# Both fc products split into fp32r halves behind the square; the first row halved by VectorE; bias rows last

### Which function is being tuned?

```python
h = jnp.maximum(_layernorm(x), 0.0)              # x is [16, 512, 128]
x0 = h
h = einsum('bnd,ed->bne', h, fc_in_w) + fc_in_b
alph = sigmoid(alpha_train)[:, None]
w_eff = w * clip(d, 0, 1) @ w.T
dt = 1 / 8
for _ in range(8):
    ax = einsum('nm,bmd->bnd', adj, h)           # adj is [512, 512]
    h = h + dt * (alph * 0.5 * (ax - h) + h @ w_eff - h + x0)
return x + h
```

### What was edited?

- Both `fr` products stand behind the square and are made of fp32r halves (three matmuls); ScalarE makes the high parts of fc and of the powers of R, VectorE the low ones.
- VectorE makes the high part of the first row block ahead of its low part; ScalarE sums that row later, in a pass of its own.
- `b_power_rows` stands behind `first_s`, in another bank; the factors `b_scaled` are made by VectorE instead of GpSimd. GpSimd's odd terms start once the normalization of batch 0 is done.
- VectorE adds the terms of C in another order, six more of them behind `z_low(0)`.
- Semaphores of the normalization count tiles, the first row's low-part matmuls run in the other order, and the banks of the first step are rotated by one.

```diff
-FR_READ = (11, 21)
+FR_READ = (11, 15)
...
-        ps_step = [[ps_acc[2], ps_acc[3], ps_st[0], ps_st[1]], [ps_tp[0], ps_tp[1], ps_acc[0], ps_acc[1]]]
+        ps_step = [[ps_st[1], ps_acc[2], ps_acc[3], ps_st[0]], [ps_tp[0], ps_tp[1], ps_acc[0], ps_acc[1]]]
-        ps_b = ps_tp[0]
+        ps_b = ps_st[1]
# GpSimd
-            pool.wait_ge(binomials_set, 1)
-            pool.wait_ge(b_powers_set, GIANT)
-            nc.gpsimd.tensor_tensor(b_scaled[:], b_powers[:]...to_broadcast([P, 2, GIANT]),
-                                    binomials[:], ALU.mult).then_inc(b_scaled_set, 1)
-
             pool.wait_ge(R_set, 4)
+            pool.wait_ge(normed_sets[0], T)
# ScalarE
+            def first_row_sums():
+                act.wait_ge(N_ready[0], 1)
+                act.wait_ge(row_in, 16)
+                nc.scalar.activation(B[:, 0], N0_sb[:, T - 1:].rearrange("p t d -> p (t d)"), ACT.Copy,
+                                     accum_out=u_col[:, 0:1]).then_inc(u0_set, 1)
+            def r_high(half):
+                act.wait_ge(R_set, 4)
+                nc.scalar.activation(R_hi[:, half * GIANT:(half + 1) * GIANT], R[:, 1 + half * GIANT:1 + (half + 1) * GIANT],
+                                     ACT.Copy).then_inc(R_hi_set, 1)
...
-            n_high(0)
             act.wait_ge(R_done, 4)
             nc.scalar.activation(R[:, 5:9, :], ps_tp[1][:], ACT.Copy).then_inc(R_set, 1)
-            for k in range(1, T):
+            act.wait_ge(fc_in, 16)
+            nc.scalar.activation(fc_hi[:], fc_sb, ACT.Copy).then_inc(fc_hi_set, 1)
+            r_high(0)
+            for k in range(1, T - 1):
                 mt_high(k)
                 n_high(k)
+            r_high(1)
+            mt_high(T - 1)
+            n_high(T - 1)
+            first_row_sums()
...
             x0T_whole(0)
-            b_rows_whole()
             x0T_whole(1)
             x0_high(1)
+            b_rows_whole()
# TensorE
             def fr(n):
-                if n:
-                    pe.wait_ge(R_set, 4)
-                else:
-                    pe.wait_ge(fc_in, 16)
-                nc.tensor.matmul(ps_fr[n][:], fc_sb, R[:, 1 + 4 * n:5 + 4 * n, :], start=True, stop=True).then_inc(FR_done, 1)
+                pe.wait_ge(fc_lo_set, 1)
+                pe.wait_ge(R_lo_set, n + 1)
+                half = slice(n * GIANT, (n + 1) * GIANT)
+                product(ps_fr[n][:], (fc_hi[:], fc_lo[:]), (R_hi[:, half], R_lo[:, half]), True, True).then_inc(FR_done, 1)
...
             powers_of_r(3, 4, 1, 4)
-            fr(0)
             for k in range(T - 1):
                 l2_high_part(k)
                 l2_low_parts(k)
             l2_high_part(T - 1)
             for m in range(T):
                 l2_last(m)
+            fr(0)
             transpose_x0(0)
             fr(1)
-            b_power_rows()
             transpose_x0(1)
             first_s(0)
             first_s(1)
+            b_power_rows()
# VectorE
-            add_c(in_turn(r_terms(0, 1, 2), r_terms(2, 1, 2), r_terms(4, 1, 2), r_terms(6, 1)))
+            add_c(r_terms(0, 1) + r_terms(2, 1) + r_terms(4, 1))
+            dve.wait_ge(N_ready[0], 1)
+            dve.wait_ge(row_in, 16)
+            nc.vector.tensor_scalar(N_hi[:, 0], N0_sb[:, T - 1:].rearrange("p t d -> p (t d)"), 1.0, None,
+                                    ALU.mult).then_inc(N0_hi_set, 1)
+            n_low(0)
             dve.wait_ge(gate_set, 1)
             mt_low(0)
-            n_low(0)
-            dve.wait_ge(R_set, 4)
-            add_fr(0)
+            add_c(r_terms(0, 2) + r_terms(2, 2) + r_terms(4, 2) + r_terms(6, 1))
             mt_low(1)
             n_low(1)
+            dve.wait_ge(fc_hi_set, 1)
+            lo_part(fc_lo[:], fc_sb, fc_hi[:]).then_inc(fc_lo_set, 1)
+            r_low(0)
             mt_low(2)
             n_low(2)
...
             normalize(0)
+            r_low(1)
+            add_fr(0)
             b_times_r(1, GIANT)
-            add_c(in_turn(r_terms(0, 3, 4), r_terms(2, 3, 4), r_terms(4, 3)) + r_terms(0, 5))
             add_fr(1)
+            dve.wait_ge(binomials_set, 1)
+            dve.wait_ge(b_powers_set, GIANT)
+            nc.vector.tensor_tensor(b_scaled[:], b_powers[:]...to_broadcast([P, 2, GIANT]),
+                                    binomials[:], ALU.mult).then_inc(b_scaled_set, 1)
...
-            add_c(r_terms(2, 5) + r_terms(0, 6, 7))
+            add_c(in_turn(r_terms(0, 3, 4, 5, 6, 7), r_terms(2, 3, 4, 5), r_terms(4, 3)))
```

More of the change, by code:

```diff
@@ L116, in build @@
         R = sb("R", [P, STEPS + 1, P])
+        R_hi, R_lo = pair("R", [P, STEPS, P])
+        fc_hi, fc_lo = pair("fc", [P, P])
         C = sb("C", [P, 2, GIANT, P])
@@ L166, in build @@
         d_set, wTd_set, R_done, R_set, FR_done = (sem(n) for n in ("d_set", "wTd_set", "R_done", "R_set", "FR_done"))
+        fc_hi_set, fc_lo_set, R_hi_set, R_lo_set = (sem(n) for n in ("fc_hi_set", "fc_lo_set", "R_hi_set", "R_lo_set"))
+        N0_hi_set, u0_set = sem("N0_hi_set"), sem("u0_set")
         odd_chain, odd_set, odd_added, eps_set = sem("odd_chain"), sem("odd_set"), sem("odd_added"), sem("eps_set")
@@ L264, in _ @@
                                         ALU.mult).then_inc(b_ungated_set, 1)
-            pool.wait_ge(binomials_set, 1)
-            pool.wait_ge(b_powers_set, GIANT)
-            nc.gpsimd.tensor_tensor(b_scaled[:], b_powers[:].rearrange("p (o i) -> p o i", o=1).to_broadcast([P, 2, GIANT]),
-                                    binomials[:], ALU.mult).then_inc(b_scaled_set, 1)
             pool.wait_ge(R_set, 4)
+            pool.wait_ge(normed_sets[0], T)
             for k in ODD:
@@ L301, in n_high @@
             def n_high(k):
[L303 to L306, removed]
-                else:
[L308 to L311, removed]
+                act.wait_ge(column_copied, 1)
+                act.wait_ge(N_ready[k], 1)
+                nc.scalar.activation(N_hi[:, k], N_sb[:, k - 1], ACT.Copy, accum_out=u_col[:, k:k + 1]).then_inc(N_hi_set, 1)
+            def first_row_sums():
[7 more added lines that the diff above has]
+                                     ACT.Copy).then_inc(R_hi_set, 1)
             def mt_high(k):
@@ L319, in x0_high @@
             def x0_high(b):
-                act.wait_ge(normed_sets[b], 1)
+                act.wait_ge(normed_sets[b], T)
                 nc.scalar.activation(x0_hi[:, b], normed[:, b], ACT.Relu).then_inc(x0_hi_set, 1)
@@ L375, in _ @@
                     act.wait_ge(rstd_set, 1)
-                ins = nc.scalar.activation(normed[:, 1, t, :], centered[:, t, :], ACT.Copy, scale=rstd[:, T + t:T + t + 1])
-            ins.then_inc(normed1_set, 1)
+                nc.scalar.activation(normed[:, 1, t, :], centered[:, t, :], ACT.Copy,
+                                     scale=rstd[:, T + t:T + t + 1]).then_inc(normed1_set, 1)
             x0_high(0)
             x0T_whole(0)
-            b_rows_whole()
             x0T_whole(1)
             x0_high(1)
+            b_rows_whole()
             l2_high(0)
@@ L393, in _ @@
             act.wait_ge(G_set, 16)
+            act.wait_ge(u0_set, 1)
             def ungate_g(t):
@@ L447, in l2_high_part @@
                 pe.wait_ge(MT_hi_set, k + 1)
-                pe.wait_ge(N_hi_set, k + 1)
+                if k:
+                    pe.wait_ge(N_hi_set, k)
+                else:
+                    pe.wait_ge(N0_hi_set, 1)
                 for m in range(T):
@@ L452, in l2_low_parts, with by_mt_low, by_n_low @@
             def l2_low_parts(k):
[L453 to L458, removed]
+                def by_mt_low():
+                    pe.wait_ge(MT_lo_set, k + 1)
+                    for m in range(T):
+                        nc.tensor.matmul(ps_acc[m][:], N_hi[:, k, m * P:(m + 1) * P], MT_lo[:, k, :], start=False, stop=False)
+                def by_n_low():
+                    pe.wait_ge(N_lo_set, k + 1)
+                    for m in range(T):
+                        nc.tensor.matmul(ps_acc[m][:], N_lo[:, k, m * P:(m + 1) * P], MT_hi[:, k, :], start=False, stop=False)
+                if k:
+                    by_mt_low()
+                    by_n_low()
+                else:
+                    by_n_low()
+                    by_mt_low()
             def l2_last(m):
@@ L467, in transpose_x0 @@
             def transpose_x0(b):
-                pe.wait_ge(normed_sets[b], 1)
                 if b == 0:
@@ L471, in transpose_x0 @@
                 for t in range(T):
+                    pe.wait_ge(normed_sets[b], t + 1)
                     ins = nc.tensor.transpose(ps_x0T[b][:, t * P:(t + 1) * P], normed[:, b, t, :], ident[:])
@@ L490, in first_s @@
                 pe.wait_ge(C_chain, FR_READ[b])
-                if b == 0:
-                    pe.wait_ge(b_rowsT_set, 1)
                 for t in range(T):
@@ L499, in b_power_rows @@
                 pe.wait_ge(b_scaled_set, 1)
-                pe.wait_ge(C_chain, FR_READ[0])
+                pe.wait_ge(x0T_set, NB)
```

(38 more changed lines are left out.)

### Where does the old version spend its time?

The page is one execution under the profiler, slowest core; times in us unless marked ns, Lnnn a source line. Parts: engine busy times, 40 slices in busy tenths (PEclk is TensorE's granted clock), DMA queues, the critical chain, the costliest instruction groups (busy, mean ns, idle before and its releaser), DMA issues.

```text
span 66.4 us, 1141 instructions; the slowest of 8 cores (65.6 to 66.4 us)
## 1 busy us (share of the span) xinstructions
PE 62.8 (95%) x392; PEld 54.5 (82%) x392; DVE 47.3 (71%) x130; ACT 29.3 (44%) x62; POOL 23.5 (35%) x60
## 2 busy tenths in 40 slices
PE   5999999999999999999999999999999999999930
PEld 5977568888884898889998888888999999999920
DVE  0176799999897779999599549977755922860650
ACT  5583898077663789949860002202012600630000
POOL 4460182690018888879500004637240000000000
PEclk9999999999999999999999999999999999999999
DMA  0869999400000007500000000000000000000052
GB/s 0 151 97 268 304 312 339 112 0 0 0 5 5 2 10 131 185 0 5 0 10 0 0 0 0 0 0 0 0 0 0 0 0 10 0 0 0 31 203 83
DMA packets 2754, 3.75 MB, mean 57 GB/s; under 512 B 308, under 2 KB 1852, under 8 KB 2748
## 3 DMA queue, kind: packets, MB, share of 16 engines
q1 hardware_dynamic: 2748, 3.68, 20.5%
HBM read 3.15 MB, written 0.53 MB: 55 GB/s over the span
## 4 chain that ended last, share of the span: by engine, by line
PE 94%; DVE 1%; issue 0%
PE ps_acc L414 10%; PE ps_acc L415 10%; PE ps_acc L416 10%; PE ps_tp L414 6%; PE ps_tp L415 6%; PE ps_tp L416 6%; PE ps_acc L450 5%; PE ps_acc L420 5%; PE ps_st L415 4%; PE ps_st L416 4%; PE ps_st L414 4%; PE ps_acc L455 4%; PE ps_acc L458 4%; PE ps_tp L425 4%; PE ps_tp L494 3%; PE ps_tp L434 3%
## 5 line engine op out<-in xcount | busy, mean ns | idle before, releaser
L346 ACT ACTIVATE S_hi<-S 128x256 fp32r<-128x256 f32 x12 | 5.0, 418 | 19.6 <-DVE S L698 19.6
L415 PE MATMUL ps_acc<-S_lo,L2T_hi 128*128 128x256 f32 x32 | 9.0, 281 | 0.0
L416 PE MATMUL ps_acc<-S_hi,L2T_lo 128*128 128x256 f32 x32 | 9.0, 281 | 0.0
L414 PE MATMUL ps_acc<-S_hi,L2T_hi 128*128 128x256 f32 x32 | 9.0, 281 | 0.0
L605 DVE TENSOR_TENSOR S_lo<-S,S_hi 128x256 fp32r<-128x256 f32 (+1 forms) x14 | 6.7, 476 | 0.5 <-ACT S_hi L346 0.5
L416 PEld LDWEIGHTS ps_acc<-S_hi,L2T_lo 128*128 128x128 f32 x32 | 6.1, 191 | 0.0
L414 PEld LDWEIGHTS ps_acc<-S_hi,L2T_hi 128*128 128x128 f32 x32 | 6.0, 189 | 0.1
L415 PEld LDWEIGHTS ps_acc<-S_lo,L2T_hi 128*128 128x128 f32 x32 | 6.0, 188 | 0.0
L283 POOL TENSOR_SCALAR gated_q<-q,gate 128x256 f32<-128x256 f32 x4 | 1.9, 478 | 11.2 <-DVE q L688 11.2
L246 POOL TENSOR_TENSOR odd<-odd,odd_term 128x128 f32<-128x128 f32 x9 | 5.0, 557 | 0.7
L420 PE MATMUL ps_acc<-const-bfloat16-1.0 128*128 128x128 bf16 x36 | 4.3, 300 | 0.8 <-PEq L875 0.8
(11 more groups left out here) (157 smaller groups left out, 177.0 us busy)
## 6 DMA issues: line engine op xcount, KB each, us to landing
NT_sb<-adjT_rows SPq DMA_DIRECT2D x3, 256.0 KB, 5.6
N_sb<-adj_rows SPq DMA_DIRECT2D x3, 192.0 KB, 5.8
xs<-x_rows SPq DMA_DIRECT2D x2, 256.0 KB, 6.3
G<-b_kept SPq DMA_DIRECT2D x1, 512.0 KB, 4.7
out<-y SPq DMA_DIRECT2D x4, 128.0 KB, 1.9
N_sb<-adj_column SPq DMA_DIRECT2D x1, 256.0 KB, 4.3
N_sb<-adj_row SPq DMA_DIRECT2D x1, 192.0 KB, 4.3
cols<-columns SPq DMA_DIRECT2D x1, 67.0 KB, 2.2
```

Source lines behind the costliest of these rows:

```text
L346: nc.scalar.activation(S_hi[(s + 1) % 2][:, t], S[:, t], ACT.Copy).then_inc(S_hi_set, 1)
L414: nc.tensor.matmul(o, a[0], b[0], start=start, stop=False)
L415: nc.tensor.matmul(o, a[0], b[1], start=False, stop=False)
L416: return nc.tensor.matmul(o, a[1], b[0], start=False, stop=stop)
```

### What were the times without the change?

| | us |
|---|---|
| median of 3 runs | 68.20 (68.19 to 68.51) |
| profiled execution, time | 68.15 |
| its span, slowest core | 66.4 (cores 65.6 to 66.4) |
| TensorE busy | 62.8 (95%) |
| VectorE busy | 47.3 (71%) |
| ScalarE busy | 29.3 (44%) |
| GpSimd busy | 23.5 (35%) |

### Faster or slower?

The kernel needs nearly the same time, 0.45% more.

| | before | changed |
|---|---|---|
| median, us | 68.25 (20 runs) | 68.50 (20 runs) |
| ratio | | 1.0045, 95% interval 1.0025 to 1.0066 |
| profiled execution, time | 68.15 | 68.36 |
| its span, slowest core (all cores) | 66.4 (65.6 to 66.4) | 66.6 (66.0 to 66.6) |
| TensorE / VectorE / ScalarE busy | 62.8 / 47.3 / 29.3 | 62.1 / 50.6 / 30.7 |

The change made the kernel slower by 0.45%, 0.3 us. The forecast was 0.25 us faster.

A forecast was written before the change was run, and what follows sets the result against it. TensorE was taken to bound the kernel, without idle time from 8.6 to 29.7 us. Sum: 0.9 - 0.2 - 0.15 - 0.3 = 0.25 us faster, 67.95 us; range 67.3 to 68.7.

The forecast's parts named there:

- The early start of the square: Ahead of the square: row on VectorE and product moved away, start near 8.0 instead of 8.9; 0.9 us gained.
- The second row block: In the square: ScalarE's longer queue puts N's high part at 10.9 where TensorE wants it at 10.7; 0.2 us lost.
- The last row block: In the square: no loss in the sum; low parts another 0.6 us late would make TensorE wait, giving 68.6 us.
- the way to the other side: VectorE queue: low parts of the last row block or of R another 0.6 us late would give 68.6 us.
- TensorE's own extra work behind the square: Behind the square: both fc products, 0.69 us added, 0.26 saved, some 0.3 of gaps gone; 0.15 us lost.
- The wait for VectorE's terms: Behind the square, before the second fc-weight product: VectorE's terms end at 22.5 against TensorE's 22.2; 0.3 us lost.
- Later bias rows, six more terms of C during the first step and the later arrival of G: First step: G about 2 us later, low part of C at 33.6, before the step ends at 35; neither should bind.

### Why was the prediction wrong?

The main cause of the measured result is the row of work that VectorE has to do before TensorE may start the second half of the first state (`first_s`), and the new place of the first fc product makes it long. TensorE writes that half to the PSUM bank in which the second fc product stands, so VectorE must have read the product into its terms of C first. Four terms of C from the first product, four bias products and four terms from the second stand there in one row, 2.8 us in all, and no term can begin before the first product is done. In the changed kernel that row ran from 20.35 to 23.12 us, and TensorE, free at 22.60, started at 23.27. Two variants with less behind the first product bring the time down from the 68.50 us of the full change. With the first product, as one fp32 matmul, and its terms put back ahead of the square, the kernel took 67.62 us. With the product left behind the square, the low halves of fc and R left out (the second of the two fp32r parts that stand for an fp32 operand) and the bias products made while VectorE waits for it, it took 67.59 us. The form of the products and the halves alone don't explain this: with both products as fp32 matmuls in the new place and no halves at all it took 68.22 us. Whether another PSUM bank for the products or for this half would remove the wait was not tried.

The measured time lies in the stated range, but it moved the other way. Point by point, from the profiled executions:

- The early start of the square was forecast as 0.9 us gained. It was 0.85. The reading was right: the first four matmuls had been held by the fc product and by the row's high part.
- The second row block was forecast to lose 0.2, as ScalarE's queue is longer. It lost 0.20.
- The last row block had no term in the sum; a late low part there was named only as the way to the other side. It lost 0.45 on the slowest core. It was taken to need another 0.6 us of lateness, but the low part of the last rows ended at 17.67 where TensorE wanted it at 17.41. VectorE had the low halves of fc and of R's first powers (0.28 and 0.68 us) ahead of it, and three of its low parts in the middle blocks took 0.94 to 0.97 us instead of 0.68 to 0.74, while GpSimd worked beside them. Without the low halves this wait was gone on five of the eight cores.
- TensorE's own extra work behind the square was forecast as 0.15. What is left for it is 0.24: 1.09 us more between the square and `make_z`, the stage behind the first state (5.42 against 4.33), less 0.85 of waiting.
- The wait for VectorE's terms was forecast as 0.3 and was 0.85: 0.67 until the second half of the first state starts, and 0.17 to 0.18 as its matmuls are spread afterwards. This is the step that failed, in the prediction's words that "VectorE ... gets eight fc terms, four bias products and a low part ... I put the end of its terms at 22.5". They ended at 23.12. The work was listed rightly, but 22.5 doesn't follow from it. In the kernel before, the normalization ended at 18.60; 0.9 later, with a low part of 0.68 and twelve operations at 0.26 behind it, the terms end at 23.3, 0.8 us later than the sum had. The trace of the changed kernel agrees with these prices: the low part of R ended at 20.20, the first term started at 20.35, and the twelve took 2.8, with one bias product at 0.53 instead of 0.28. That TensorE's matmuls are spread behind a wait had no price at all.
- The prediction counted this wait from VectorE's queue alone. The row has a second limit, the end of the first product, and in the changed kernel both come at almost the same time (20.20 and 20.35), so that taking one away leaves the other. Without the low halves, 1.6 us less on VectorE, the kernel took 68.30 us, 0.39% above the one before: VectorE stood idle for 1.52 us until the first product was done. Only with the halves out and the bias products moved into that idle time did the time fall, to 67.59 us (0.59% below); moving them with the halves in place gave 68.29 us, not to be told from the kernel before.
- Later bias rows, six more terms of C during the first step and the later arrival of G were forecast to cost nothing. That held: the first step began 5.6 us after the start of `make_z` in both, and the stage with the products of C behind it took 11.15 in both, though the first low part of C ended at 34.9 and not at 33.6.

The terms as measured add up: -0.85 + 0.20 + 0.45 + 0.24 + 0.85 = 0.89 us, and `make_z` begins 0.92 later, counted from the last product of powers of R (18.00 against 17.08; 0.90 on the mean of the cores). The measured time rose by 0.3 only. Two things lie between. That product itself comes earlier in the changed kernel, at 6.77 against 7.00 us of the span on the mean of the cores, so the first step begins only 0.69 later (30.33 against 29.64); why was not traced. And the time is that of the slowest core, while the cores of the kernel before lie further apart: in 48 executions beside the experiments their spans went from 65.2 to 66.2 us on average between the fastest and the slowest core, in 15 of the changed kernel from 66.0 to 66.65, seen on different chips. That leaves the slowest core 0.45 later and the median core 0.7 (65.7 and 66.4). What is left between 0.45 and the measured 0.3 was not traced.

### What carries over to other kernels?

When a small product is moved from ahead of a long stage to behind it, move its consumers with it in the estimate: their whole row then stands between the product and the next wait, and it is the start and the length of that row, not the busy share of the engine, that count. Add the row up from its own prices: here that gave 23.3 us where 22.5 stood in the sum. An engine that is late in a chain can be waiting itself; look at what ended its idle time in a variant where it has less to do, before calling its queue the cause. A gain at the start of a stage whose operands another engine makes in turn is worth only what the last of them allows: here 0.85 us at the first row block was 0.17 at the last, on the slowest core. And a time that falls as expected can fall by another way: in the run of 67.62 us `make_z` began no earlier than in the kernel before.

The Trainium skill (Perfetto Trace Analysis, Optimization Strategies) advises to work on the engines that the matmul engine waits for. This case agrees for the wait that TensorE had on VectorE (16% of the chain), with the bound that 1.6 us less work there left the time about where it was (0.39% above the kernel before, against 0.45%), while the same cut with another order of its work was worth 1% (0.59% below).

### What did the runs show of the hardware that was not expected?

VectorE's operations with two inputs in SBUF take longer while GpSimd works. The timeline of VectorE in the changed kernel, and below it that of GpSimd at the same time:

```profile
10.65 0.95 DVE L630 TENSOR_TENSOR N_lo<-N_sb,N_hi 128x512 fp32r<-128x512 f32 x1
...
13.21 0.94 DVE L630 TENSOR_TENSOR N_lo<-N_sb,N_hi 128x512 fp32r<-128x512 f32 x1
```

```profile
10.05 1.00 POOL L256 TENSOR_TENSOR N_sb<-N_sb,diag_blocks 128x128 f32<-128x128 f32 x1
...
12.79 0.82 POOL L256 TENSOR_TENSOR N_sb<-N_sb,diag_blocks 128x128 f32<-128x128 f32 x1
```

Both sides stretch: 0.94 and 0.95 against 0.68 for the same low part without company, and 0.82 and 1.00 against 0.46 for GpSimd's. Not every overlap does it to VectorE: its low part at 9.98 took 0.75, as without company, beside GpSimd's 1.00. A stretch is seen behind the square, where a bias product took 0.53 instead of 0.28 while GpSimd made its odd terms. The terms of C that read one input from PSUM stayed at 0.28 in the same stretch. The Trainium skill (GPSIMD Engine Reference, 1. Specifications) says that GpSimd's SBUF interfaces are shared with VectorE, with contention for instructions that have two SBUF inputs; the traces agree.

The first matmuls behind a wait are spread. The eight passes of one half of `first_s` issue in 0.89 us in a running sequence and took 1.06 behind the wait at 23.27; the matmul behind the wait at 17.72 is followed after 0.33 instead of 0.23. So at these two places a wait of TensorE cost 0.1 and 0.17 us beyond its length.
